# A recurrent stage with its history in time order, no loop, running sums on VectorE and the cell state in PSUM

**Profiler page.** One profiled execution on the slowest core, in us unless ns is written; L12 is line 12 of the kernel. 1 busy time (PEld: TensorE's weight loads), 2 busy tenths in 40 slices (PEclk: granted clock), 3 DMA queues, 4 the chain that ended last, 5 costly groups with the idle time before them and its releaser, 6 DMA issues. The chain is left out here.

```text
span 1109.9 us, 20788 instructions
## 1 busy us (share of the span) xinstructions
PE 783.5 (71%) x5681; PEld 547.0 (49%) x5686; DVE 542.5 (49%) x1859; ACT 368.8 (33%) x1753; POOL 370.4 (33%) x510
## 2 busy tenths in 40 slices
PE   0141057269908999999999999996496868899910
PEld 0110035158705555565565655554275715799910
DVE  6151012265685444444444444345667865488831
ACT  0000023135425555554545454543254201233300
POOL 6773710453061111121111111112012027754656
PEclk9995578676857999999988899898599555799965
DMA  1294034204003000000000000000310000466712
GB/s 20 71 125 21 26 82 104 50 17 86 0 1 133 2 0 0 0 0 0 0 0 0 0 0 0 0 0 1 53 24 1 1 6 26 107 142 138 155 39 51
DMA packets 105205, 41.12 MB, mean 37 GB/s; under 512 B 94454, under 2 KB 100825, under 8 KB 104921
## 3 DMA queue, kind: packets, MB, share of 16 engines
q1 hardware_dynamic: 59450, 21.11, 8.3%
q0 software_dynamic: 8192, 7.37, 5.3%
q10 hardware_dynamic: 37536, 12.33, 4.4%
HBM read 20.60 MB, written 20.19 MB: 37 GB/s over the span
## 5 line engine op out<-in xcount | busy, mean ns | idle before, releaser
L1132 PE MATMUL bank<-mask,ones_b 128*64 128x512 bf16 x832 | 233.5, 403 | 0.0
L1121 PEld LDWEIGHTS bank<-ring,wh 128*64 128x64 f32 x2048 | 149.1, 144 | 120.8 <-DVE ring L1191 113.1
L1121 PE MATMUL bank<-ring,wh 128*64 128x16 f32 x2048 | 169.6, 215 | 13.8 <-DVE ring L1191 13.7
L1185 DVE TENSOR_TENSOR terms<-forget,cells 64x16 f32<-64x16 f32 x256 | 55.0, 215 | 150.6 <-ACT forget L1148 150.6
L594 ACT COPY xT<-bank 64x256 f32<-64x256 f32 x148 | 54.4, 368 | 157.3 <-PE bank L585 92.5
L1132 PEld LDWEIGHTS bank<-mask,ones_b 128*64 128x64 bf16 x832 | 78.1, 116 | 51.5 <-issue 14.8
L1148 ACT ACTIVATE forget<-bank 64x16 f32<-64x16 f32 x256 | 45.5, 178 | 149.1 <-PE bank L1121 149.0
L1453 POOL DMA_INDIRECT rows_in<-xc,pos_i x64 | 62.7, 980 | 68.1 <-POOLq L1408 48.9
L1191 DVE TENSOR_TENSOR ring<-emit,tanc 64x16 f32<-64x16 f32 x256 | 43.0, 168 | 72.3 <-ACT tanc L1157 72.3
L1236 POOL TENSOR_TENSOR add<-gT 64x128 f32<-64x128 f32 x32 | 14.4, 449 | 190.1 <-DVE gT L1175 190.1
L1157 ACT ACTIVATE tanc<-cells 64x16 f32<-64x16 f32 x256 | 55.4, 216 | 57.7 <-DVE cells L1188 56.3
(11 more groups left out here) (230 smaller groups left out, 1458.7 us busy)
## 6 DMA issues: line engine op xcount, KB each, us to landing
xb<-rows_in SPq DMA_DIRECT2D x76, 128.0 KB, 2.2
rows_out<-yb ACTq DMA_DIRECT2D x48, 128.0 KB
rows_in<-place SPq DMA_DIRECT2D x2, 1792.0 KB, 8.5
rows_in<-place ACTq DMA_DIRECT2D x4, 768.0 KB, 11.0
rows_out<-hT ACTq DMA_DIRECT2D x22, 128.0 KB, 2.7
late<-in_L_ffn_W SPq DMA_DIRECT2D x1, 2048.0 KB
late<-in_L_tok_rule_transform SPq DMA_DIRECT2D x1, 1600.0 KB, 32.2
rows_in<-xc,pos_i POOLq DMA_INDIRECT x64, 2.1
```

The lines of the kernel that those rows point to most:

```text
L1121: nc.tensor.matmul(gate_sums(q, k), m.wh[:, q * C:(q + 1) * C], m.ring[:, (k - 1) % RING, :], start=False, stop=True, skip_group_check=Tru ...
L1132: nc.tensor.matmul(gate_bank(w % 3, k + AHEAD)[0:C, :], m.ones_b[:, 0:C], m.mask[:, 0:512], start=True, stop=True, skip_group_check=True)
L1185: nc.vector.tensor_tensor(m.terms[:, :, 1], m.forget[:], m.cells[:, :, 1], ALU.mult).then_inc(entered, 1)
```

**Timings so far.**

| | before |
|---|---|
| time, median of three runs | 1122.63 us |
| profiled execution, span | 1109.9 us |
| busy share PE, DVE, ACT, POOL | 71%, 49%, 33%, 33% |
| h of the first and of the last step begin (L1191) | 344.31 us, 765.10 us |
| tanh of the cell from SBUF (L1157, 256 times) | 216 ns |
| gate from PSUM (L1152, 256 times) | 179 ns |
| cell scan (L1188), product with the old cell (L1185) | 239 ns, 215 ns |
| VectorE's usual wait before L1185 | 0.59 us |
| POOL in the stage, per group: L1236, L1239, L1241, L1229 | 449, 599, 448, 394 ns |
| ACT_TABLE_LOAD at L1148 | 8 of 1283 ns |
| output stage, VectorE L1275 (8 times) | 680 ns |
| output stage ends (next stage's first load issued) | 795.3 us |

**Task.**

```python
def _L0_ffn_ref(x, W_ih, W_hh, b_ih, b_hh, W_lin, b_lin, fw_att, bw_att):
    x_proj = jnp.einsum('btd,gd->btg', x, W_ih) + b_ih + b_hh
    def step(carry, xp):
        h, c = carry
        gates = xp + h @ W_hh.T
        i, f, g, o = jnp.split(gates, 4, axis=-1)
        c = jax.nn.sigmoid(f) * c + jax.nn.sigmoid(i) * jnp.tanh(g)
        h = jax.nn.sigmoid(o) * jnp.tanh(c)
        return ((h, c), h)
    ...                                   # 256 steps; lstm_out is b, t, h
    logits = jnp.einsum('bth,lh->btl', lstm_out, W_lin) + b_lin
    g = jax.lax.stop_gradient(jnp.argmax(logits, axis=-1).astype(lstm_out.dtype))[..., None]
    w = g * lstm_out
    inc = jnp.cumsum(w, axis=1)
    prefix = inc - w
    suffix = inc[:, -1:, :] - inc
    return 2.0 * lstm_out + prefix * fw_att + suffix * bw_att
...
h = h + _L0_ffn_ref(_layernorm(h, axis=-1), ...)
```

**Change tried.** The loop is gone: all 256 steps are written out, and every wait is on a constant. h goes straight into one history in time order (states), whose upper 64 partitions are zero. The cell lives in PSUM, bank 7, partitions 64 to 127, with its SBUF partners on the same partitions. One logit difference replaces two logits. VectorE weighs, scans and adds both shares, one operation each in steps 1 to 4 of the next group; ScalarE carries the last sum over; GpSimd has nothing to do. The rows of DRAM that must be zero are written from the zero half of states, where a filled buffer was used. In the output stage one matmul for each 128 tokens contracts 64 channels and 16 one-hot rows, so that doubling, transposing and adding the batch row's total are all in it.

In the diff, removed lines of the two functions shown above are left out where they are many.

```diff
--- before.py
+++ after.py
@@ -24,9 +24,7 @@
 EPS = 1e-5
 DEPTH = 4
 TURN = 4
-STEPS = 32
 AHEAD = 8
-RING = 2 * AHEAD
 GROUP = 8
 SLOTS = 4
 WARMERS = 4
@@ -189,7 +187,8 @@
 
         late = sb("late", [P, s.EXPERTS * s.HID])
         self.rules = late[:, 0:s.RULES * C].rearrange("d (r c) -> d r c", c=C)
-        self.hist = late[0:C, 0:T]
+        self.states = late[:, 0:T]
+        self.mixed = late[0:C + s.B, T:2 * T]
         self.w1_all = late[0:C + 1, :].rearrange("d (e h) -> d e h", h=s.HID)
         self.w2_all = sb("w2_all", [P, s.EXPERTS, C])
         self.b2_all = sb("b2_all", [s.EXPERTS, C])
@@ -224,25 +223,23 @@
         self.wh = sb("wh", [P, 4 * C])
         self.bsum = sb("bsum", [C + 1, 2, 4 * C])
         self.wlin = sb("wlin", [C, 2])
-        self.wlinb = sb("wlinb", [C, 2, C])
-        self.blin = sb("blin", [C, 2])
+        self.wline = sb("wline", [C, 1])
+        self.wlinb = sb("wlinb", [C, C])
+        self.blin = sb("blin", [C, 3])
         self.fwbw = sb("fwbw", [C, 4])
         self.xseq = sb("xseq", [C + 1, T + AHEAD * B])
-        self.ring = sb("ring", [P, RING, B])
-        self.forget = sb("forget", [C, B])
-        self.emit = sb("emit", [C, B])
-        self.factors = sb("factors", [C, B, 2])
-        self.terms = sb("terms", [C, B, 2])
-        self.cells = sb("cells", [C, B, 2])
-        self.tanc = sb("tanc", [C, B])
-        part = lambda k: self.gT[0][:, k * AHEAD * B:(k + 1) * AHEAD * B].rearrange("c (b t) -> c b t", b=B)
-        self.twice, self.gt = part(0), part(1)
-        self.share = part(2)
-        self.lg0 = self.gT[1][:, 0:AHEAD * B]
+        self.h0 = sb("h0", [P, B])
+        self.mixer = sb("mixer", [C + B, C])
+        self.diag = sb("diag", [C, C])
+        self.forget = sb("forget", [P, B])[C:P]
+        self.emit = sb("emit", [P, B])[C:P]
+        self.factors = sb("factors", [P, B, 2])[C:P]
+        self.terms = sb("terms", [P, B, 2])[C:P]
+        self.cells = self.bank[7][C:P, 480:480 + 2 * B].rearrange("c (b t) -> c b t", b=B)
+        self.tanc = sb("tanc", [P, B])[C:P]
         self.keep = sb("keep", [C, B, 1 + AHEAD])
         self.add = sb("add", [C, B, 1 + AHEAD])
         self.sums = sb("sums", [C, B, 1 + AHEAD])
-        self.ta, self.tb = self.place[0:C, 0:T], self.spread[0:C, 0:T]
 
         self.wr = sb("wr", [C + 1, s.EXPERTS])
 
@@ -351,8 +348,11 @@
         link(nc.vector.tensor_copy(m.wi[0:C, q * C:(q + 1) * C], bank[2][0:C, r * C:(r + 1) * C]))
         link(nc.vector.tensor_copy(m.wh[0:C, q * C:(q + 1) * C], bank[3][0:C, r * C:(r + 1) * C]))
         link(nc.vector.tensor_copy(m.wi[C:C + 1, q * C:(q + 1) * C], m.bsum[C:C + 1, 0, r * C:(r + 1) * C]))
-    for l in range(2):
-        link(nc.vector.tensor_scalar(m.wlinb[:, l, :], m.ones[0:C, 0:C], m.wlin[:, l:l + 1], None, ALU.mult))
+    link(nc.vector.tensor_tensor(m.wline[:], m.wlin[:, 1:2], m.wlin[:, 0:1], ALU.subtract))
+    link(nc.vector.tensor_scalar(m.wlinb[:], m.ones[0:C, 0:C], m.wline[:, 0:1], None, ALU.mult))
+    link(nc.vector.tensor_tensor(m.blin[:, 2:3], m.blin[:, 0:1], m.blin[:, 1:2], ALU.subtract))
+    link(nc.vector.tensor_scalar(m.mixer[0:C, :], m.ident[0:C, 0:C], 2.0, None, ALU.mult))
+    link(nc.vector.tensor_scalar(m.diag[:], m.ident[0:C, 0:C], m.fwbw[:, 1:2], None, ALU.mult))
 
     link(nc.vector.tensor_scalar(m.fwbw[:, 2:3], m.fwbw[:, 0:1], 0.5, None, ALU.mult))
     link(nc.vector.tensor_scalar(m.fwbw[:, 3:4], m.fwbw[:, 1:2], -0.5, None, ALU.mult))
@@ -394,7 +394,7 @@
                      (m.wraw[1][:], ins["L0_ffn_W_hh"].rearrange("(k p) c -> p k c", p=P)),
                      (m.bsum[s.C:s.C + 1, 0, :], row(ins["L0_ffn_b_ih"])),
                      (m.bsum[s.C:s.C + 1, 1, :], row(ins["L0_ffn_b_hh"])),
-                     (m.blin[:], view(ins["L0_ffn_b_lin"], 0, [[0, s.C], [1, 2]])),
+                     (m.blin[:, 0:2], view(ins["L0_ffn_b_lin"], 0, [[0, s.C], [1, 2]])),
                      (m.wlin[:, 0:1], view(ins["L0_ffn_W_lin"], 0, [[1, s.C], [1, 1]])),
                      (m.wlin[:, 1:2], view(ins["L0_ffn_W_lin"], s.C, [[1, s.C], [1, 1]])),
                      (m.fwbw[:, 0:1], view(ins["L0_ffn_fw_att"], 0, [[1, s.C], [1, 1]])),
@@ -434,13 +434,12 @@
                 nc.vector.memset(m.xT[k][s.C:P, :, :], 1.0).then_inc(filled, 1)
             nc.vector.memset(m.rules[s.C:P, :, :], 0.0).then_inc(filled, 1)
             nc.vector.memset(m.xseq[:], 1.0).then_inc(filled, 1)
-            nc.vector.memset(m.factors[:], 0.0).then_inc(filled, 1)
+            nc.vector.memset(m.factors, 0.0).then_inc(filled, 1)
             nc.vector.memset(m.add[:], 0.0).then_inc(filled, 1)
             nc.vector.memset(m.keep[:, :, 0:1], 0.0).then_inc(filled, 1)
             nc.vector.memset(m.keep[:, :, 1:], 1.0).then_inc(filled, 1)
-            nc.vector.memset(m.cells[:], 0.0).then_inc(filled, 1)
             nc.vector.memset(m.wh[s.C:P, :], 0.0).then_inc(filled, 1)
-            nc.vector.memset(m.ring[:], 0.0).then_inc(filled, 1)
+            nc.vector.memset(m.h0[:], 0.0).then_inc(filled, 1)
 
             link = Link(dve, m)
             dve.wait_ge(rules_got, 16 * NT)
@@ -964,6 +963,9 @@
                                                    accum_out=m.stat[k][:, 4 + j:5 + j])
                     ins.then_inc(xp, 1)
 
+            if layer == 0:
+                one_hot = m.ident[C:C + s.B, C:C + s.B].unsqueeze(2).to_broadcast([s.B, s.B, s.L])
+                nc.scalar.copy(m.mixed[C:C + s.B, :].rearrange("c (b t) -> c b t", b=s.B), one_hot)
             roots(0)
             each_turn(act, turn)
 
@@ -1068,21 +1070,14 @@
 
 def lstm(nc, m, s):
 
...
+    C, B, L = s.C, s.B, s.L
+    summed, forgot, entered, celled, tanned, hidden = (
+        m.sem(f"lstm_{x}") for x in ("summed", "forgot", "entered", "cell", "tanh", "hidden"))
+    lined, weighted, scanned, carried, added, mixed = (
+        m.sem(f"lstm_{x}") for x in ("lined", "weighted", "scanned", "carried", "added", "mixed"))
+    emptied, cleared = m.sem("lstm_emptied"), m.sem("lstm_cleared")
+    groups = L // AHEAD
+    mixed3 = m.mixed[0:C, :].rearrange("c (b t) -> c b t", b=B)
 
     def gate_bank(q, k):
         return m.bank[2 * q + k // AHEAD % 2]
@@ -1091,203 +1086,156 @@
         at = k % AHEAD * B
         return gate_bank(q, k)[0:C, at:at + B]
 
+    def group_steps(g):
+        return slice(g * AHEAD * B, (g + 1) * AHEAD * B)
+
+    def logit_sums(g):
+        return m.bank[6 + g % 2][0:C, 0:AHEAD * B]
+
+    def by_row(t):
+        return t.rearrange("c (t b) -> c b t", b=B)
+
     with nc.Block() as block:
 
-        def project(k, first):
-
+        def project(k):
             for q in range(4):
...
+                nc.tensor.matmul(gate_bank(q, k)[0:C, 0:AHEAD * B], m.wi[:, q * C:(q + 1) * C],
+                                 m.xseq[:, k * B:(k + AHEAD) * B], start=True, stop=False, skip_group_check=True)
+
+        def logits(g):
+            nc.tensor.matmul(logit_sums(g), m.wlinb[:], m.states[0:C, group_steps(g)], start=True, stop=True,
+                             skip_group_check=True).then_inc(lined, 1)
 
         @block.tensor
         def _(pe):
...
+            project(0)
+            for k in range(L):
+                if k > 0:
+                    pe.wait_ge(hidden, k)
+                h = m.states[:, (k - 1) * B:k * B] if k > 0 else m.h0[:]
+                for q in range(4):
+                    nc.tensor.matmul(gate_sums(q, k), m.wh[:, q * C:(q + 1) * C], h,
+                                     start=False, stop=True, skip_group_check=True).then_inc(summed, 1)
+                if k % AHEAD == 0 and k > 0:
+                    logits(k // AHEAD - 1)
+                if k % AHEAD == AHEAD - 1:
+                    if k + 1 < L:
+                        project(k + 1)
+                else:
+                    for w in range(WARMERS - 1 if k % AHEAD == 0 else WARMERS):
+                        nc.tensor.matmul(gate_bank(w % 3, k + AHEAD)[0:C, :], m.ones_b[:, 0:C], m.mask[:, 0:512],
+                                         start=True, stop=True, skip_group_check=True)
+            pe.wait_ge(hidden, L)
+            logits(groups - 1)
 
         @block.scalar
         def _(act):
...
+            def carry(g):
+                act.wait_ge(scanned, g + 1)
+                nc.scalar.copy(m.add[:, :, 0:1], m.sums[:, :, AHEAD:AHEAD + 1]).then_inc(carried, 1)
+
+            for k in range(L):
+                act.wait_ge(summed, 4 * k + 1)
+                nc.scalar.activation(m.forget, gate_sums(0, k), ACT.Sigmoid).then_inc(forgot, 1)
+                act.wait_ge(summed, 4 * k + 2)
+                nc.scalar.activation(m.factors[:, :, 1], gate_sums(1, k), ACT.Sigmoid).then_inc(entered, 1)
+                act.wait_ge(summed, 4 * k + 3)
+                nc.scalar.activation(m.terms[:, :, 0], gate_sums(2, k), ACT.Tanh).then_inc(entered, 1)
+                act.wait_ge(summed, 4 * k + 4)
+                nc.scalar.activation(m.emit, gate_sums(3, k), ACT.Sigmoid)
```

(124 more changed lines are left out.)

46 lines of the change are left out of this document (removed).

**Effect.** The kernel now needs 4.4% less time.

| | before | after |
|---|---|---|
| time, median (4 runs each, taken together) | 1122.02 us | 1070.3 us |
| ratio after/before, 95% interval | | 0.956 (0.950 to 0.962) |
| span of the profiled execution | 1109.9 us | 1068.8 us |
| h of the first, of the last step begin | 344.31, 765.10 us | 345.49, 723.26 us |
| recurrent stage, first to last h | 420.8 us | 377.8 us |

The kernel is 51.7 us faster by its medians. The two profiled executions differ by 41.1 us: the recurrent stage gives 43.0, the output stage 7.5, the first h comes 1.2 later, and what follows takes 8.2 more, in code that the change doesn't touch. There the granted clock tells the difference. Windows of the kernel after (stretch, its length, busy us of PE, PEld, DVE, ACT, POOL, then the granted clock, DMA share, GB/s): the whole recurrent stage, and two stretches of 10 us in the second attention layer.

What follows compares the result with a forecast made beforehand. The prediction took the recurrent stage to be bound by latency, a chain of dependent steps across engines. Its terms, -18 - 5 - 11 - 3 - 10 = -47 us, gave 1075 us, range 1062 to 1089.

Steps and rivals of the forecast that it cites:

- GpSimd's contention: Recurrent stage: steps with GpSimd working beside VectorE take longer, 0.57 us per group of eight; removing GpSimd saves 18 us.
- Loop turns: Recurrent stage: an activation table load of 1.28 us lengthens the step at each of seven turns; removing them saves 5 us.
- TensorE's clock: Recurrent stage: slow steps at a lower granted clock, after turns and at the start, cost 17 us; 11 come back.
- Cell in PSUM: Recurrent stage: tanh reads the cell in 179 ns instead of 216, VectorE may pay some back; -3 us for 256 steps.
- The feared case: Recurrent stage: VectorE pays over 0.18 us more per step for PSUM cell, some 1130 us; slower was given 0.03.
- Output stage: After the recurrence: sixteen VectorE passes (11.4 us) and GpSimd's tail go, a final chain and 3 us wait come; net -10 us.

**Why the prediction was right, point by point.**

The prediction was 1075 us, -47 us; measured were 1070.3 and -51.7. Its sum had five terms. Four came out within 3 us; the fifth, the clock, gave 6.6 us more than its 11, for reasons that the prediction had only in part. That the total lies so near is in part luck: too little for the clock was partly made up by too much for the output stage, and 2.6 us of the clock's gain is a fall at the start of the stage that the traced execution after happened not to have.

**Main cause.** The recurrent stage, a chain of 256 dependent steps, went from 420.8 to 377.8 us between its first and its last h: 43.0 us of the 51.7. By intervals between steps these are 17 us of longer steps in which GpSimd hindered VectorE, 17.6 of steps at TensorE's lower clock, 5.0 of loop turns and 5 of a faster undisturbed step (1.49 to 1.47 us); they add up to 44 to 45, within 2 of the difference. The output stage gave another 7.5.

**GpSimd's contention, predicted -18, measured -17.** Right in cause and in size. The three longer steps of each group (1.66, 1.68, 1.73 us) are gone; one of 1.55 is left. In the kernel before, the operations of VectorE that ran beside GpSimd in those steps took 0.30 to 0.39 us instead of 0.17 (product with the old cell) and 0.22 (scan). Shown by experiment as well: with GpSimd made busy on scratch in the new kernel with the kinds of operations it had before, on whose results nothing waits, two of the three steps were long again and the steps gave back 11 us; with two-input operations in place of its copy and its product with a scalar all three were, for 15 us. VectorE's scan took 0.42 to 0.46 us instead of 0.24 in the first of these kernels, beside GpSimd's two-input operations. The Trainium skill (SBUF: State Buffer, "Who interferes with whom") states that a VectorE instruction with two SBUF inputs contends with a GpSimd instruction that reads SBUF, and that one with at most one SBUF input, outside the modes that take both ports, doesn't. The cases with two inputs on either side agree. But a contiguous copy on GpSimd, which reads SBUF as well, left a scan begun beside it at 0.24 us, and a product with a scalar left the product for h at 0.17, and the measurement decides. The new kernel's product with the old cell has one input in SBUF, so moving the cell may have taken away some hindrance too; no run separates this. VectorE's four new operations (415, 449, 425 and 343 ns in the mean) did fit its wait.

**Loop turns, predicted -5, measured -5.0.** Right. Written-out loops in the old kernel removed seven of eight table loads in the stage, and the turn's step went from 2.37 to 1.80 us. A ScalarE loop in the new kernel whose body found its table loaded had turns of 1.47 or 1.48 us, so the load at the turn was the price and not the loop.

**TensorE's clock, predicted -11, measured -17.6.** The term that was mis-sized, and its reason was half wrong at best. I put the falls down to the turns and expected those at the start and in mid-turn to stay. All went. The start (2.6 us) is luck: of the other new kernels traced, all but one lost 1 to 4 us there.

That a wait of TensorE at a turn makes its clock fall is shown: with a table load brought back at each turn of the new kernel TensorE waited 1.9 to 3.5 us there, and the clock fell seven times out of seven, 16.3 us. For the kernel before, where the wait behind the turn that was read was 0.60 us, it isn't: every turn is also the first step of a group. Of its 7 falls after the start 4 lay behind turns, of which there are 7, and 3 behind the 24 other first steps; and when the loops alone were written out, there were 16 falls, all behind first steps, the stage grew to 429.8 us and the kernel was slower, 1131 us (ratio 1.009, 1.005 to 1.013). So to take the turns away isn't what stopped the falls.

What these falls share is that they began behind the first step of a group. A third unused matmul (filler) in that step of the old kernel, with the loops written out, went with 10 falls in mid-stage instead of 16; two instead of three in the new kernel went with 3, where three had none. GpSimd's long steps of 1.65 to 1.70 us in the new kernel, with three, brought none. So the filler that one logit matmul left room for is a likely part of the gain, and long steps by themselves are not shown to be a cause. What of the old first step weighs most (1.80 us against 1.65, two logit matmuls against one) stays open, and each count is of one execution. The Trainium skill (TensorE: Matmul & The Clock Gate, "What's actually happening") states that the default is the throttled state and that activity releases it. The trace agrees in kind, with 0.50 (1.2 GHz) and 1.00 (2.4 GHz) in stretches of one level; but TensorE's busy time alone doesn't tell the clock: in the output stage of the kernel after the engine worked without a gap for 9.00 us, and the granted clock was 0.50 throughout.

**Cell in PSUM, predicted -3, measured -4.7.** With the cell alone put back into SBUF a step took 1.49 us again. tanh reads PSUM in 178 ns instead of 213, and the scan takes 236 instead of 221, on the chain; VectorE's product with the old cell, which it could have slowed, took 175 instead of 173. The feared case, 0.18 us per step lost by VectorE, is far from the 15 ns measured.

**Output stage, predicted -10, measured -7.5.** The 11.4 us of VectorE's passes are gone with GpSimd's tail. Their replacement is longer than I took: the first eight output matmuls keep VectorE waiting for 3.77 us, which I had at 3, and the later ones for another 2.4, which I had not counted. These matmuls took 422 ns each in the mean, at a granted clock of 0.50: it had fallen when the recurrent stage was over.

**The rest.** Two executions differ by microseconds outside the change: the second attention layer and what follows took 8.2 us more in the profiled execution after, with the clock at 0.54 and 0.58 where it had been 1.00. The profiled span of before, 1109.9 us, lay 12 below that kernel's median, that of after 1.5 below its own. Which stage held those 12 in the timed runs no trace shows; so -51.7 is the difference of medians, and only 43.0 + 7.5 of it are placed.

**What to carry to other kernels.**

In a chain of short dependent steps, list the intervals from one step's result to the next before changing anything: the undisturbed step, the periodic extra, the turn and the slow-clock stretches are then four different prices with four different remedies. Taking GpSimd off while VectorE is on the chain paid 17 us here, and work that had been moved to GpSimd to relieve VectorE fitted VectorE's own waits. Don't expect a loop written out to help by itself: here it removed seven table loads, worth 5 us, and the kernel was 0.9% slower all the same, since TensorE's clock fell 16 times instead of 7.

**What the runs showed of the hardware.**

- A loop of ScalarE's with the table already loaded ahead of it had no load at its turns (1 load in the stage, 378.9 us); one square root ahead of the same loop put a load at each of the seven turns (9 loads in the stage with the first and the square root's own), with some 3.0 us of idle time of ScalarE ahead of six of them.
- GpSimd's two-input operations on 64x128 stretch a VectorE scan that starts beside them from 0.24 to 0.42 or 0.46 us; its contiguous copy did not. A contiguous product with a scalar met only h, which kept its 0.17 us. In the old kernel, where GpSimd read strided sums, the scan took 0.36 us beside the product with a scalar, so layout or the moment may matter; this wasn't separated.
- At the lower clock a step is bound by TensorE: four fillers take 1.89 us instead of 1.03, and the steps are 2.50 us instead of 1.49. So the fillers are also most of what a fall costs.
- The granted clock was 0.50 for 9.00 us in which TensorE was busy throughout, in the output stage of the kernel after.
